# Query products by grid rows between the value products by grid columns, in an attention with relative positions

### Which function is being tuned?

```python
def rel_pos_embed(N, table_v, table_h):
    n = N - 1
    s = int(n ** 0.5)
    r = jnp.arange(n)
    dv = r[None, :] // s - r[:, None] // s
    dh = r[None, :] % s - r[:, None] % s
    iv = jnp.clip(dv, -L, L) + L + 1
    ih = jnp.clip(dh, -L, L) + L + 1
    iv = jnp.pad(iv, ((1, 0), (1, 0)))
    ih = jnp.pad(ih, ((1, 0), (1, 0)))
    return table_v[iv] + table_h[ih]
...
attn = jnp.einsum('bhid,bhjd->bhij', q, k) * scale
rpk = rel_pos_embed(N, rk_v, rk_h)
attn = attn + jnp.einsum('bhid,ijd->bhij', q, rpk) * scale
attn = jax.nn.softmax(attn, axis=-1)
out = jnp.einsum('bhij,bhjd->bhid', attn, v)
rpv = rel_pos_embed(N, rv_v, rv_h)
out = out + jnp.einsum('bhij,ijd->bhid', attn, rpv)
out = out.transpose(0, 2, 1, 3).reshape(B, N, H * HD)
return out @ wproj + bproj
```

### Which lines change?

TensorE's order between two halves changes; the other engines' programs stay as they were. Before: all value products by rows and by columns, then all query products. After: value rows; value columns 0 and 1; query set 0; columns 2; query set 1; columns 3; query set 2; columns 4 and 5; query sets 3 to 5 (by grid columns) and the first token.

```diff
+            def value_columns(i, half, m):
+
+                wait = waiter(pe, i)
+                gs, n = H_SETS[m]
+                if m < 4:
+                    wait("rel_v_copied", half * NV + NV + m - 3)
+                else:
+                    wait("rel_h_added", half * (NHS + 1) + m - 2)
...
+            def query_bank_free(i, half, m):
+
+                wait = waiter(pe, i)
+                if m == 0:
+                    wait("pairs_ready", half * 6 + 6)
+                if m == 2:
+                    wait("khi_ready", half * 6 + 6)
+                    wait("klo_ready", half * 6 + 6)
+                if m >= 4:
+                    wait("table_rows_act", half * NTS + m - 3)
+                    wait("table_rows_dve", half * NTS + m - 3)
+
+            def query_set(i, half, m):
+
+                query_bank_free(i, half, m)
+                side, runs = TABLE_SETS[m]
+                table = rqv if side == "v" else rqh
+                for a in range(max(len(gs) for gs, n in runs)):
+                    for z, (gs, n) in enumerate(runs):
+                        if a < len(gs):
...
+                                t_banks[m % 4][64 * z:64 * z + 64, a * NPR * n:(a + 1) * NPR * n],
+                                table[:, gs[a] + 1, :], query_tokens(side, gs[a], n), start=True, stop=True)
+                last.then_inc(sg["table_product"], 1)
...
+            def both_tables(old, new):
+
+                value_rows(*old)
+                value_columns(*old, 0)
+                value_columns(*old, 1)
+                query_set(*new, 0)
+                value_columns(*old, 2)
+                query_set(*new, 1)
+                value_columns(*old, 3)
+                query_set(*new, 2)
+                for m in range(4, NHS):
+                    value_columns(*old, m)
+                for m in range(3, NTS - 1):
+                    query_set(*new, m)
+                query_first_token(*new)
...
-                value_tables(i, 0)
-                query_tables(i, 1)
+                both_tables((i, 0), (i, 1))
...
-                    value_tables(i, 1)
-                    query_tables(i + 1, 0)
+                    both_tables((i, 1), (i + 1, 0))
```

More of the change, by code:

```diff
@@ L1616, in fill, with value_rows @@
                         queries_part(i + 1, 0, x - 33)
-            def value_tables(i, half):
+            def value_rows(i, half):
                 wait = waiter(pe, i)
@@ L1642, in value_tables @@
                     last.then_inc(sg["rel_product"], 1)
[L1643 to L1649, removed]
-                            last = nc.tensor.matmul(
[L1651 to L1678, removed]
+            def value_columns(i, half, m):
[5 more added lines that the diff above has]
+                    wait("rel_h_added", half * (NHS + 1) + m - 2)
+                for a, g in enumerate(gs):
+                    for par in range(2):
+                        last = nc.tensor.matmul(
+                            r_banks[(1 + NV + m) % 4][64 * par:64 * par + 64, a * NPR * n:(a + 1) * NPR * n],
+                            rv[RH:128, g + 1, :], group_tokens(work[RH:128, par::2, :], "h", g, n),
+                            start=True, stop=True)
+                last.then_inc(sg["rel_product"], 1)
@@ L1679, in query_tables, with query_first_token @@
+            def query_first_token(i, half):
                 m = NTS - 1
-                bank_free(m)
+                query_bank_free(i, half, m)
                 nc.tensor.matmul(t_banks[m % 4][0:64, 0:NPR], rqv[:, 0, :], pairs[:, :, L - 1], start=True, stop=True)
@@ L1683, in query_tables, with value_tables @@
                                  stop=True).then_inc(sg["table_product"], 1)
+            def query_tables(i, half):
+                for m in range(NTS - 1):
+                    query_set(i, half, m)
+                query_first_token(i, half)
+            def value_tables(i, half):
+                value_rows(i, half)
+                for m in range(NHS):
+                    value_columns(i, half, m)
+            def both_tables(old, new):
[12 more added lines that the diff above has]
+                query_first_token(*new)
             def row_scores(wait, u, c, bank):
```

### What does the profiler show before the change?

One profiled execution on the slowest core, in us unless ns is written; L12 is line 12 of the kernel. 1 busy time (PEld: TensorE's weight loads), 2 busy tenths in 40 slices (PEclk: granted clock), 3 DMA queues, 4 the chain that ended last, 5 costly groups with the idle time before them and its releaser, 6 DMA issues. The chain is left out here.

```text
span 1972.7 us, 31316 instructions
## 1 busy us (share of the span) xinstructions
PE 1681.4 (85%) x10783; PEld 1457.6 (74%) x10784; DVE 1131.5 (57%) x2031; ACT 948.7 (48%) x1567; POOL 330.2 (17%) x456
## 2 busy tenths in 40 slices
PE   5886279999438999999989999999999898659994
PEld 5756246666237998989989989889899897637773
DVE  4347622232457868777678678687786784432222
ACT  1112012222046776766857857757768675212220
POOL 1200144445210100001001001010010010123331
PEclk9986579999769999999999999999999998569997
DMA  3206101111531011001011110110010100701114
GB/s 98 96 1 149 53 30 42 44 42 42 114 105 50 10 34 39 17 26 41 17 28 45 34 40 10 34 39 18 26 40 17 27 14 18 237 27 32 32 33 106
DMA packets 64752, 93.87 MB, mean 48 GB/s; under 512 B 17411, under 2 KB 51925, under 8 KB 64238
## 3 DMA queue, kind: packets, MB, share of 16 engines
q1 hardware_dynamic: 55934, 74.35, 13.2%
q0 software_dynamic: 8688, 17.80, 3.1%
HBM read 70.92 MB, written 21.06 MB: 47 GB/s over the span
## 5 line engine op out<-in xcount | busy, mean ns | idle before, releaser
L2269 DVE TENSOR_TENSOR a_Plo<-a_PT,a_Phi 125x756 fp32r<-125x756 f32 x288 | 282.1, 979 | 72.5 <-ACT a_PT L2021 71.4
L2021 ACT ACTIVATE a_Phi<-a_S 125x756 fp32r<-125x756 f32 x288 | 231.4, 803 | 153.6 <-PE a_O L1813 127.2
L2159 DVE TENSOR_REDUCE a_nmx<-a_M 125x1 f32<-125x752 f32 x248 | 232.8, 939 | 104.2 <-PE a_M L1688 102.9
L918 PE MATMUL m_psG<-m_w,m_xgT 96*128 (+1 forms) x680 | 246.5, 506 | 5.5 <-ACT m_xgT L996 2.8
L1508 POOL TENSOR_TENSOR a_qlo<-a_work,a_qhi 127x750 fp32r<-127x750 f32 x48 | 79.2, 1659 | 985.1 <-PE a_S L1794 511.1
L2021 ACT ACTIVATE a_PT<-a_S 125x756 f32<-125x756 f32 x288 | 230.2, 799 | 0.0
L918 PEld LDWEIGHTS m_psG<-m_w,m_xgT 96*128 96x128 f32 (+1 forms) x680 | 125.4, 194 | 89.6 <-issue 23.9
L1794 PE MATMUL a_S<-a_qhi,a_khi 128*125 128x378 f32 x576 | 152.6, 346 | 15.0 <-DMA a_qhi<-a_mrow 7.9
L1806 PE MATMUL a_O<-a_Phi,a_vhi 125*128 125x378 f32 x576 | 150.3, 342 | 1.4 <-issue 1.1
L1813 PE MATMUL a_O<-a_Plo,a_vhi 125*128 125x378 f32 x576 | 147.5, 337 | 0.4 <-DVE a_Plo L2269 0.2
L1794 PE MATMUL a_S<-a_qhi,a_klo 128*125 128x378 f32 x576 | 147.0, 336 | 0.0
(11 more groups left out here) (361 smaller groups left out, 3019.7 us busy)
## 6 DMA issues: line engine op xcount, KB each, us to landing
m_w<-in_m_w SPq DMA_DIRECT2D x24, 576.0 KB, 12.9
a_qhi<-a_rdens SPq DMA_DIRECT2D x48, 187.5 KB, 3.3
a_wkv<-a_w4k SPq DMA_DIRECT2D x8, 768.0 KB, 4.9
a_wq<-a_w4q SPq DMA_DIRECT2D x8, 768.0 KB, 6.5
a_wkv<-a_w4v SPq DMA_DIRECT2D x8, 768.0 KB, 5.8
a_qhi<-a_mrow SPq DMA_DIRECT2D x288, 0.5 KB
m_got<-m_Y SPq DMA_DIRECT2D x8, 504.0 KB
m_w<-in_m_w SPq DMA_DIRECT2D x8, 288.0 KB, 14.6
```

What stands on the lines that cost most here:

```text
L918: last = nc.tensor.matmul(psG[buf][:, g, 0:half], xgT[0:kr, buf, k, :], w1[0:kr, bass.ds(e, 1), k, g * half:(g + 1) * half].rearrange("d o ...
L2021: last = nc.scalar.activation(to[:, wd % 2, :].rearrange("p (a l) -> p a l", a=2), psS[wd % 2][0:P, :, 0:HP], ACT.Exp, scale=SCALE)
L2159: v.tensor_reduce(nmx[:, u % 2, c:c + 1], bank[0:P, :, 0:376], AX.XY, ALU.max, negate=True).then_inc(sg["max_ready"], 1)
L2269: v.tensor_tensor(Plo[:, wd % 2, :], PT[:, wd % 2, :], Phi[:, wd % 2, :].bitcast(F32), ALU.subtract).then_inc(sg["exp_rest"], 1)
```

### What were the times without the change?

| | |
|---|---|
| time, median of 3 runs | 1984.16 us (1982.27 to 1985.26) |
| the profiled execution | 1974.42 us, span 1972.7 us |
| mean granted TensorE clock | 0.92 of full speed |
| busy share of the span | TensorE matmul 85%, weight load 74%, VectorE 57%, ScalarE 48%, GpSimd 17% |

### Did it help?

Run time went up by 0.84%.

The changed kernel takes 1997.0 us (median of 6 runs, 1993.48 to 2001.47) against 1981.21 us for the kernel before in runs beside it. The ratio is 1.0084, 95% interval 1.0062 to 1.0106: slower by 16.6 us (12 to 21 us). The profiled execution is the slowest of the six (2001.47 us), and that of the kernel before (1974.42 us) lies under the medians of its own runs; so the spans of the two traces, 1999.8 and 1972.7 us, differ by more than the kernels do, and what follows is read from the change of half itself.

What follows compares the result with a forecast made beforehand. The prediction took VectorE to set the end between two halves, its sums late by 2.7 us at each of seven changes: 7 x 2.7 = 19 us, and 1984 + 19 = 2003 us, between 1996 and 2011 us 8 times in 10.

Steps and rivals of the forecast that it cites:

- VectorE, not TensorE, sets the end of the stretch: Between two halves VectorE works almost without a gap; TensorE then waits 1.03 us for its table rows before the token values.
- the three query sets delay the sums: 56 query instructions ahead of the last column products make VectorE's sums late by 2.2 to 3.6 us, taken as 2.7 us.
- the pace of the kernel before: Between halves, the first 48 query instructions took 3.08 us, mostly at clock 0.50; at that pace 56 take 3.6 us.
- a gap of some 3 us opens in TensorE: Ahead of the fifth query set, TensorE waits some 3 us for VectorE's first table row.
- some tenths more if the clock falls in that gap: If the clock falls in TensorE's gap of some 3 us, some tenths of a us come on top.
- 7 x 2.7 = 19 us: Seven changes of half have both sides, each 2.7 us later: 19 us added to 1984 us gives 2003 us.
- the way it might have been faster: If TensorE sets the end between halves, a steady clock returns 1.2 us each, 9 us in all: 1975 us; faster 0.04.

### Why the kernel became slower, and where the forecast was right and wrong

The main cause: between two halves VectorE is the engine that the next stage waits for. It takes six column sums (the old half's value products by grid columns, added to the output), three divisions and then its copies of the new half's query products, in that order. The change put three query sets of TensorE in front of the last column products, so VectorE waited 3.5 us between its sums where it had waited 0.6 us, and its program had nothing else to take in that time. Its last copy came 3.0 us later at six of the seven changes of half with both sides, and 1.7 us at the other, 19.7 us in all; token values and queries came later with it. With VectorE allowed to copy the first three query sets between its sums, and TensorE's order left as changed, the loss went: ratio 1.0010 (0.9992 to 1.0028) instead of 1.0084 (1.0062 to 1.0106). With one query set moved instead of three, the last copy was 1.1 us late at each change and the kernel 7.1 us (4 to 10 us) slower.

- Forecast: VectorE, not TensorE, sets the end of the stretch. Right: the wait ahead of the token values stayed VectorE's, and when its copies came in time, the time came back though TensorE's column products were as late as in the changed kernel.
- Forecast: the three query sets delay the sums by 2.2 us at the full clock and 3.6 us at the pace of the kernel before, taken as 2.7 us. The clock did stay at 1.00 through these products, as hoped, and the delay still was 3.0 us. The step that was mis-sized left out a term: at the full clock the kernel before needs 1.74 us for the first 48 instructions and 0.29 us for the next 8, 2.0 us and not 2.2 us; the other 0.95 us goes with the six changes between column and query products. With the three sets in one block, two changes of kind instead of six, the delay was 2.4 us. So it is partly luck that 2.7 us came near 3.0 us: the 0.5 us over 2.2 us stood for a clock that might fall, and it didn't.
- Assumed by the forecast: the pace of the kernel before, read at its first change, is that of all seven. Wrong: its clock fell around these products at three of the seven. At the third, without a fall, the first 48 query instructions took 1.74 us, and not 3.08 us as at the first.
- Forecast: a gap of some 3 us opens in TensorE. Right: 2.95 us ahead of the fifth query set.
- Forecast: some tenths more if the clock falls in that gap. Wrong in place: the clock fell to 0.50 behind all seven gaps, on query products by grid columns, and that cost next to nothing (2.90 instead of 2.84 us for thirty). Where the fall reached the token values, in two of the seven, their first ten products took 3.4 instead of 2.08 us; spread over seven changes that is 0.4 us, the size forecast. Not foreseen: at two other changes a fall some 18 us later, with 1.5 us more up to the next change. Falls aren't the main cost. In the trace, 16.7 of the 22.4 us between the first and the seventh change are VectorE's late copies, and 5.7 us go with falls. With VectorE copying early, token values met a fall at six of the seven changes, and the loss was gone. With spare products in TensorE's gap, half as much time was spent at 0.50, and the kernel was 17.5 us (12 to 23 us) over the one before; there token values still met a fall at two of the seven.
- Forecast: 7 x 2.7 = 19 us, and with 1984 us before, 2003 us. Measured: 16.6 us (12 to 21 us) and 1997.0 us; 3 us of the difference are the kernel before, which had 1981.21 us in the runs beside it. The late copies that the trace shows add up to 19.7 us, within that interval, and falls of the clock come on top in the changed kernel's trace. Why the measured loss lies under their sum is open. The kernel before pays for falls too: one during its column products made its last copy 1.3 us later at one of the seven changes of half, and 21 later runs of it go from 1971.48 us at a mean granted clock of 0.919 to 1983.06 us at 0.912. Where the clock falls in the executions that weren't profiled no run shows.
- Forecast, the way it might have been faster: TensorE sets the end, and a clock that stays up gives back 1.2 us at each change of half. The clock did stay up through these products, but TensorE then only waited longer. Nor was there as much to give back: in the kernel before the clock had fallen there at three of the seven changes, and at the first and the second VectorE's last copy came as soon after the first column product (14.95 us) as at the third, without a fall.

### What carries over to other kernels?

Before putting work of one engine between pieces that another engine awaits, look at what that other engine can do in the wait: if that engine sets the end of the stretch and its program takes the new results only later, the early work buys nothing and its length is the loss. Here the loss went only when the consumer's order followed the producer's. Price the insertion by the delay of the consumer's last wait, changes between kinds of matmul included.

### What did the runs show of the hardware that was not expected?

Going from column products (weights of 32 rows by 64) to query products (128 by 64) and back has a price. In the kernel before 48 column instructions in a row took 1.74 us:

```profile
992.61 1.97 PE L1650 MATMUL a_O<-a_work,a_rv 32*64 32x84 f32 x48
994.35 1.29 PE L1650 MATMUL a_S<-a_work,a_rv 32*64 32x84 f32 x31
```

That is 0.87 us for 24. In the changed kernel 24 such instructions between two query sets hold TensorE for 721.66 - 720.63 = 1.03 us, at the same clock. The sum over six changes is 0.95 us, about 0.16 us each; with two changes instead of six the delay was 2.4 instead of 3.0 us, 0.15 us for each of the four. The Trainium skill, "TensorEngine Tiling (Array Packing)", section Key Properties, says that changing the tiling mode drains the TensorE; the trace agrees with such a price, though it doesn't show the drain itself.

The query products by grid columns, which read every 27th token, took as long at half clock as at the full one. In the changed kernel, at the third change of half, and in the kernel before:

```profile
1010.78 2.90 PE L1680 MATMUL a_S<-a_pairs,a_rqh 128*64 128x84 f32 x30 [2.96 <-DVE a_work L2241]
```

```profile
1000.94 2.84 PE L1675 MATMUL a_S<-a_pairs,a_rqh 128*64 128x84 f32 x30 [0.85 <-DVE a_work L2207]
```

The windows over them grant a clock of 0.50 in the changed kernel and 1.00 in the kernel before:

```profile
1010.80:1013.40 2.60, 2.60 (x30) 2.52 (x31) 2.50 (x5) 0.98 (x2) 0.00 (x0) 0.50 0.00 0
```

```profile
1000.90:1003.50 2.60, 2.56 (x30) 2.41 (x31) 2.51 (x5) 1.66 (x4) 0.00 (x0) 1.00 0.00 0
```

Thirty instructions take 2.90 us at half clock and 2.84 us at the full one. The query products by grid rows, which read neighbouring tokens, do go by it: 48 took 3.08 us where the clock was mostly at 0.50 and 1.74 us at 1.00. Whether the reading in steps is the reason no run shows. So where a fall of the clock landed on these products, as it did at this change of half, it cost next to nothing.

The clock also fell while TensorE worked on. In the kernel before, at the first change of half, TensorE worked without a gap from 718.12 us on, its busy share was 1.00 in each window from 719 to 724 us, almost all of it column products, and the clock fell to 0.50 at 724.2 us. With query sets among the column products it fell there at none of the seven changes. What decides it isn't shown: with the same products the kernel before had no fall at four of its seven changes.
